# Distances to the lanes of a recurrence through a DRAM buffer: four writes and four reads in place of 32 direct copies

### What is the reference?

```python
# first layer: dynamic time warping between ctx (small) and layernorm(x) (large)
D = sqrt(max(aa + bb - 2 * small @ large.T, 0))      # 128 x 128 distances
R[i, j] = D[i, j] + min(R[i-1, j], R[i, j-1], R[i-1, j-1])
# walk back from R[127, 127] to R[0, 0]; rows of small are summed into the columns on the path
expanded[j] += small[i]                              # for each (i, j) of the path
x = x + tanh(g_xattn) * expanded
# second layer: 8 routed experts (top 2) and a shared one on layernorm(x)
shared = silu(X @ sW1 + sb1) @ sW2 + sb2
activation = sqrt(softplus(X @ routing_W.T + expert_bias))
top_vals, top_idx = top_k(activation, 2)
routed = sum over the two chosen experts e of top_val * (silu(X @ rW1[e] + rb1[e]) @ rW2[e] + rb2[e])
x = x + tanh(g_ffn) * (shared + routed)
```

### What was edited?

`send` now writes one item's distances, all 128 partitions and four bands, into a DRAM buffer `lane_rows` of shape [band, side and item, row, 32]; each of the four writes consists of 512 pieces of 128 bytes. `receive` reads one band for all eight lanes that hold it, once all four writes have landed, and puts each row of 32 floats into columns 1 to 32 of a row of 33. The writes of items 0 to 2 and the reads of bands 0 and 2 are issued by SyncE, the write of item 3 by ScalarE, the reads of bands 1 and 3 by GpSimd. The steps wait for band q at step 2q instead of for everything at step 0.

```diff
+        lane_rows = nc.dram_tensor("lane_rows", [QB, 2 * B, HS, W], F32, kind="Internal").ap()
...
-        def send(eng, b, side, q, done):
-
-            eng.wait_ge(dst_r, 2 * b + side + 1)
-            lane = QUAD * b + SIDE * side + q
-            eng.dma_start(Dall[lane:lane + 1, LAG * q:LAG * q + HS, 1:W + 1],
-                          dist[HS * side:HS * side + HS, b, W * q:W * q + W]).then_inc(done, 16)
-
-        SENDS = {"sync": [(b, side, q) for b in range(3) for side in range(2) for q in range(2)],
-                 "pool": [(b, side, 2 + q) for b in range(3) for side in range(2) for q in range(2)] + [(3, 1, 3)],
-                 "act": [(3, 0, q) for q in range(QB)] + [(3, 1, q) for q in range(QB - 1)]}
+        def send(eng, b):
+
+            eng.wait_ge(dst_r, 2 * b + 2)
+            eng.dma_start(lane_rows[:, 2 * b:2 * b + 2, :, :].rearrange("q s r w -> (s r) q w"),
+                          dist[:, b, :].rearrange("p (q w) -> p q w", w=W)).then_inc(sent, 16)
+
+        def receive(eng, q):
+
+            eng.wait_ge(sent, 16 * B)
+            eng.wait_ge(dall_init, 2)
+            eng.dma_start(Dall[q::SIDE, LAG * q:LAG * q + HS, 1:W + 1], lane_rows[q, :, :, :]).then_inc(dall[q], 16)
...
-            sync.wait_ge(dall_init, 2)
-            for b, side, q in SENDS["sync"]:
-                send(sync, b, side, q, dall[0])
+            for b in range(B - 1):
+                send(sync, b)
+            receive(sync, 0)
+            receive(sync, 2)
...
-            pool.wait_ge(dall_init, 2)
-            for b, side, q in SENDS["pool"]:
-                send(pool, b, side, q, dall[1])
+            receive(pool, 1)
+            receive(pool, 3)
...
-            act.wait_ge(dall_init, 2)
-            for b, side, q in SENDS["act"]:
-                send(act, b, side, q, dall[2])
+            send(act, B - 1)
...
             for t in range(T):
-                if t == 0:
-                    for n, queue in enumerate(("sync", "pool", "act")):
-                        dve.wait_ge(dall[n], 16 * len(SENDS[queue]))
-                else:
+                if t:
                     dve.wait_ge(costs, t)
...
+                if t < LAG * QB and t % LAG == 0:
+                    dve.wait_ge(dall[t // LAG], 16)
```

More of the change, by code:

```diff
@@ L220, in build_kernel @@
         c_in = [sem(f"c_in{b}") for b in range(B)]
-        dall, minus_r, xnT2_r = [sem("dall0"), sem("dall1"), sem("dall2")], sem("minus_r"), sem("xnT2_r")
+        sent, dall, minus_r, xnT2_r = sem("sent"), [sem(f"dall{q}") for q in range(QB)], sem("minus_r"), sem("xnT2_r")
         w_in, gates_in, small_in, late_in = sem("w_in"), sem("gates_in"), sem("small_in"), sem("late_in")
```

### Where does the old version spend its time?

One profiled execution on the slowest core, in us unless ns is written; L12 is line 12 of the kernel. 1 busy time (PEld: TensorE's weight loads), 2 busy tenths in 40 slices (PEclk: granted clock), 3 DMA queues, 4 the chain that ended last, 5 costly groups with the idle time before them and its releaser, 6 DMA issues.

```text
span 117.3 us, 2198 instructions; the slowest of 8 cores (114.4 to 118.4 us)
## 1 busy us (share of the span) xinstructions
PE 81.1 (69%) x574; PEld 57.6 (49%) x574; DVE 93.1 (79%) x577; ACT 64.4 (55%) x125; POOL 44.1 (38%) x85
## 2 busy tenths in 40 slices
PE   3899700301899989493347697768999359999970
PEld 3688700300896655352227595555656044665740
DVE  5698910019999999999999988879375999996992
ACT  1746306990652454999990000036489999495700
POOL 7698994220005820022200069301204753333510
PEclk9999955555559999999955899999999995999999
DMA  3989239229100000000000000000000000000005
GB/s 87 207 204 266 36 35 25 6 51 304 54 3 3 0 0 0 0 8 0 1 6 5 0 0 0 6 0 0 0 0 6 0 3 0 0 0 0 0 0 179
DMA packets 7887, 4.37 MB, mean 37 GB/s; under 512 B 2602, under 2 KB 7876, under 8 KB 7876
## 3 DMA queue, kind: packets, MB, share of 16 engines
q1 hardware_dynamic: 6036, 3.30, 13.5%
q10 hardware_dynamic: 1424, 0.84, 3.8%
q0 software_dynamic: 416, 0.11, 1.0%
HBM read 3.44 MB, written 0.52 MB: 34 GB/s over the span
## 4 chain that ended last, share of the span: by engine, by line
DVE 50%; PE 19%; DMA 11%; ACT 8%; ACTq 4%; issue 4%; POOL 1%; DVEq 1%; SPq 1%; POOLq 0%
DVE arena L1177 10%; DVE arena L1186 8%; PE bank L1020 7%; DMA Dall<-dist 7%; PE bank L969 6%; DVE arena L1183 5%; DVE junk L1255 5%; ACTq L302 4%; DVE DF L1156 4%; DMA xt<-x 4%; DVE LF L1161 4%; DVE xt L1386 3%; ACT arena L696 1%; DVE junk L1268 1%; ACT Dall L703 1%
## 5 line engine op out<-in xcount | busy, mean ns | idle before, releaser
L1177 DVE TENSOR_TENSOR arena<-arena 128x32 f32<-128x32 f32 x70 | 14.3, 204 | 11.0 <-DMA Dall<-dist 11.0
L864 PE MATMUL bank<-DF,gather 128*128 128x128 f16 x64 | 10.9, 231 | 13.1 <-DVE LF L1161 13.1
L1020 PE MATMUL bank<-w,Dall 128*128 128x256 f16 x108 | 14.3, 279 | 3.2 <-POOL Dall L395 2.4
L395 POOL TENSOR_TENSOR Dall<-turned,Dall 128x512 f16<-128x512 f32 x9 | 10.4, 1157 | 15.6 <-ACT turned L706 15.6
L1183 DVE TENSOR_TENSOR_SCAN arena<-arena,Dall 128x33 f32<-128x33 f32 x70 | 15.3, 219 | 0.0
L864 PEld LDWEIGHTS bank<-DF,gather 128*128 128x128 f16 x64 | 6.6, 104 | 17.2 <-DVE DF L1156 15.6
L969 PE MATMUL bank<-xT,w 128*128 128x512 f16 x54 | 14.2, 408 | 0.3 <-ACT xT L503 0.3
L1020 PEld LDWEIGHTS bank<-w,Dall 128*128 128x128 f16 x108 | 10.0, 100 | 7.5 <-POOL Dall L395 3.5
L1386 DVE SCALAR_TENSOR_TENSOR xt<-bank,gout,xt 128x256 f32<-128x256 f32 x32 | 13.0, 475 | 0.1
L739 PE MATMUL bank<-ident,ones 128*128 128x128 f32 x60 | 11.4, 342 | 2.1 <-POOL ones L354 1.8
L739 PEld LDWEIGHTS bank<-ident,ones 128*128 128x128 f32 x60 | 10.3, 247 | 2.7 <-POOL ones L354 1.8
(11 more groups left out here) (264 smaller groups left out, 201.5 us busy)
## 6 DMA issues: line engine op xcount, KB each, us to landing
w1f<-L_ffn_rW SPq DMA_DIRECT2D x2, 512.0 KB, 7.4
w2f<-L_ffn_rW SPq DMA_DIRECT2D x1, 1024.0 KB, 6.9
ct<-ctx ACTq DMA_DIRECT2D x4, 128.0 KB, 4.4
xt<-x SPq DMA_DIRECT2D x4, 128.0 KB, 3.8
out<-xt SPq DMA_DIRECT2D x2, 128.0 KB, 1.9
out<-xt ACTq DMA_DIRECT2D x2, 128.0 KB, 1.8
Dall<-dist POOLq DMA_DIRECT2D x13, 8.0 KB, 5.5
Dall<-dist SPq DMA_DIRECT2D x12, 8.0 KB, 6.5
```

Of the source, the lines that this page charges most:

```text
L395: return nc.gpsimd.tensor_tensor(o, whole, high, ALU.subtract)
L864: mm = nc.tensor.matmul(pFlags[:, :, W * q:W * q + W], gather[:, kind, q, lanes_of], flags[:, rows, :], start=(n == 2 and kind == 0), stop ...
L1020: mm = nc.tensor.matmul(pY[s][k], halves[:, s % 3, a, S * k:S * k + S], w2[:, b, expert[s], :], start=(k % 2 == 0 and (a, b) == (0, 0)), s ...
L1177: nc.vector.tensor_tensor(M[:, t, 1:W + 1], R[:, t, 1:W + 1], R[:, t, 0:W], ALU.min).then_inc(mrow, 1)
```

### How fast was the old version?

| | |
|---|---|
| Time, median of 3 runs | 120.99 us (120.56 to 121.81) |
| Profiled execution, its time | 120.3 us |
| Span of the page's core | 117.3 us (cores 114.4 to 118.4) |
| VectorE busy | 93.1 us (79%) |
| TensorE busy | 81.1 us (69%) |
| ScalarE busy | 64.4 us (55%) |
| GpSimd busy | 44.1 us (38%) |
| Step waits for the distances to land, page's core | 11.0 us |
| Chain that ended last: VectorE, TensorE, DMA | 50%, 19%, 11% |

### Faster or slower?

The kernel now needs 4.1% less time.

The kernel after takes 116.36 us (median of 10 runs, 115.62 to 116.68), the kernel before 121.35 us beside it (10 runs, 120.56 to 123.35). The ratio is 0.9587, with a 95% interval of 0.9552 to 0.9623: 5.0 us, or 4.1%, faster.

The account below looks back on a forecast made before the run. VectorE's wait for distances, carried by 32 small transfers, was taken as the bound. A first row 5.7 us earlier was counted as about 4 us at the end: 121.0 - 4.0 = 117.0 us, range 114.3 to 120.4.

Parts of the forecast that it names:

- What bounds the kernel there: Before the first step: 12.8 us from last square root to lanes, put down to 32 small transfers on three queues, not bandwidth.
- The sum: Start of the recurrence: distances at 14.4, plus 3.5 write, plus 3.5 read; first row near 21.5 instead of 27.2 us.
- The later bands have 1 us of slack each: In the recurrence on VectorE: bands after the first, needed at rows 2, 4 and 6, have 1 us of slack each.
- Weight preparation does not move with it wholly, so 4 of 5.7 us: Beside the recurrence, ending on ScalarE at 62.5 us: it moves only partly, so about 4 us count at the end.
- The discount of 1.7 us: At the kernel's end: the 5.7 us gained at the first row counted as about 4 us, because of weight preparation.
- The way to slower: In the transport: doubled pieces drain at 391 packets in 4 us, row starts near 30 us, time 124; slower 0.10.

### Why the direction and the time were right, and which steps were not

The main cause: the steps on VectorE stood still until the last distance had reached its lane, and the change shortens that stand in two ways of similar size. The steps ended at 57.8 us instead of 62.2 (median of the cores), and everything behind them took as long as before (core 7: 55.0 us against 54.5). With the change in place but the first step made to wait for all four bands, the kernel took 118.49 us against 116.36: starting on one band is worth 2.1 us. The remaining 2.9 of the 5.0 us come from the transport; the runs give both shares to about 0.7 us.

**The DRAM buffer is not needed for the gain.** With the 32 direct copies kept, issued sorted by band and waited for by band, the kernel took 116.61 us. With only their order changed and one wait for all, it took 118.16 (four executions, 116.13 to 119.09), about the 118.49 of the DRAM route with one wait.

**What bounds the kernel there: right, but half seen.** The forecast put the 12.8 us from the last square root to the first step down to 32 small transfers and not to bandwidth. The issue is real: with 32 writes into the DRAM buffer in place of four, the kernel took 120.37 us, 4.0 us more, and the reads went out at 20.8 us instead of 16.2 (medians of the cores). The other part, 8.4 us of landing behind the last issue, was taken as what small transfers cost. It was a backlog of this order of issue. The forecast had looked at the DMA engines from 14 to 18 us, where packets took 0.24 and 0.31 us in each 2 us; in the next 2 us, not looked at, they took 1.85 us at only 30 GB/s on core 7, and with the same copies sorted by band 0.29 us. On core 7 the copies that SyncE issued landed in 3.3 us at 11 to 13 us of the span and in 8.4 us at 17 to 19.5; sorted by band they landed in 2.2 and 3.5 us, and in the same order but into DRAM in 1.8 and 1.9. The old order went to lanes 0, 1, 16, 17 in turn; going to 0, 16, 1, 17 gave 118.43 us.

The Trainium skill, page "SBUF — State Buffer", section "Door 1: The DMA port swizzle", says that four neighbouring partitions share one of 16 DMA ports and that a step of 32 stays on it, while 16 and 64 lead to another. By it the kernel's 32 lanes lie on four ports, and the old order visits each twice running. The better times of the two other orders agree with that; no run here shows ports themselves.

**The sum: near in total, off in its terms.** The first row was forecast at 21.5 us on core 7: distances ready at 14.4, 3.5 us for the write, 3.5 for the read. It came at 19.85. The write took 2.5 us with its issue. The read of band 0 took 3.9; GpSimd's two reads took 5.3 and 5.6. The other 1.0 us belongs to no hop: the last square root of core 7 was ready at 13.41 us in this execution instead of 14.44, and the eight cores scatter from 12.7 to 14.6 us after and from 12.8 to 14.4 before. The forecast had also taken the core that started last, at 27.22 us; the median of the cores was 25.4, so the start moved by 5.4 us in the median, to 20.0, and by 7.4 on core 7, where 5.7 was forecast. Holding back the weight loads behind the reads shortened GpSimd's reads by 0.5 us on two cores and not at all on a third, so their length is mostly their own.

By the Trainium skill, page "DMA: Bandwidth & Descriptors", section "Why a DMA increments its semaphore by 16 and not by 1", a DMA whose slowest dimension has 8 entries, as the 8 lanes of a read, runs on 8 of the 16 DMA engines, while the writes with 128 have all of them. That would fit reads of 3.9 to 5.6 us against 2.3 for a write of the same 512 pieces, though not the difference between SyncE's and GpSimd's reads; no run here tried it.

**"The later bands have 1 us of slack each": missed.** They landed later than that. The steps stood another 0.65 us on core 7 and 1.6 us in two waits on core 4 (mean of the cores 1.1 us), and that is why a start 5.4 us earlier ended only 4.4 us earlier.

**"Weight preparation does not move with it wholly, so 4 of 5.7 us": the premise held, the price was nothing.** In the median of the cores ScalarE finished the preparation at 57.7 us instead of 60.9, 3.2 us earlier, while the steps ended 4.4 us earlier. On core 7 it moved by 5.4 us: ScalarE was done with issuing at 13.83 us instead of 18.91, 5.1 us earlier where some 3 were forecast, and the 1 MB load went out at 20.62 us instead of 22.98 and landed in 6.4 us instead of 8.9. But it cost nothing: in neither kernel does TensorE wait for this work on any core, not even core 1 after the change, where it ended at 62.0 us, 3.8 us behind the steps. The worry was sound in kind: with the small loads and the 1 MB load held until all bands had landed, it ended some 8 us behind the steps on core 3, the kernel took 119.36 us, and VectorE waited 2.2 us for this work on every core. The discount of 1.7 us stood in for the missed waits of 1.1 us. The two errors largely cancelled to 117.0 against 116.36, which is luck.

**The way to slower, twice as many pieces draining at the slow rate of 20 to 24 us and a time of 124 us: did not occur.** That rate, 391 packets in 4 us on core 7, was seen with the direct copies in their old order; in the same 4 us of the kernel after, 1,090 packets passed.

**Open.** Which property of the order makes the backlog is not settled: the order that swaps sides still rose from 2.2 to 4.7 us, and it also changed ScalarE's seven copies. Why GpSimd's reads took 5.3 us or more and SyncE's first read 3.9 us is open too. Whether sorted reads or writes on fewer ports would shorten the DRAM route further was not tried.

### What carries over to other kernels?

Before rebuilding a transport of many small copies, look at how their landing time grows from the first to the last issue: growth from 3 to 8 us was a backlog at the destination, and reordering the same copies removed about 3 us at no cost. Look also at how long packets take right up to the last landing: 1.85 us in 2 us at 30 GB/s marked the backlog, and the 0.31 us of the 2 us before that did not show it. Let a pipelined consumer wait for each part where it needs it, and have the parts arrive in that order; here that was worth 2.1 us with the DRAM route. A load queued behind the transport is part of its price: when it went out some 6 us later, the kernel lost 3.0 us though the steps ended earlier.

### What did the runs show of the hardware that was not expected?

- Landing of an 8 KB copy in 64 pieces of 128 bytes into one partition: 8.0 to 8.5 us at the end of a train that visits neighbouring partitions in turn, 3.2 to 3.6 us for the same train sorted by band, 1.7 to 2.0 us into DRAM (core 7, issues at 17 to 19.5 us).
- Issue did not grow with the number of pieces: 0.36 to 0.39 us for a write of 512 pieces, 0.5 to 0.6 us in the median for a copy of 64. A read of 512 pieces took 0.59 to 0.73 us to issue on SyncE and 0.81 to 1.08 us on GpSimd. The Trainium skill, page "DMA: Bandwidth & Descriptors", section "Rules for kernel authors", advises to coalesce many small transfers into one large; the 4.0 us between 32 writes and four agree.
- The same 64 KB in 512 pieces took 1.9 us (SyncE, median of three) and 2.5 us (ScalarE) from SBUF into DRAM. From DRAM into eight partitions it took 5.3 to 5.6 us issued by GpSimd and at most 3.9 us for the first read, issued by SyncE (core 7).
- The time that packets took in a window of 2 us (18 to 20 us, core 7, mean over the engines): 1.85 us with the copies in their old order, 0.29 us sorted, 0.23 us with the sides swapped, 0.28 us into DRAM, each at 30 to 44 GB/s.
